# Expert blocks of a four-stage transformer kernel: 128-row bias operand, earlier weight splits, prefix sums for the counts, another row order for the results

## The diff under test

Four things. (1) The selection and the split biases have 128 rows instead of 16, with zeros below. (2) The first weight's high copies (ScalarE) and low subtractions (GpSimd) are made inside the attention, one expert a pair of batches; half of the second weight's high copies and three of its subtractions come before the routing. (3) VectorE makes prefix sums over the 8 tiles, and two matmuls give counts and totals, in both routings. (4) Results are stored at row partition x 8 + tile instead of tile x 128 + partition.

```diff
-            sp.dma_start(ypair[:].rearrange("p a i d -> p (a i) d"), ytab.rearrange("(c p) d -> p c d", p=P)).then_inc(in_y, 16)
+            sp.dma_start(ypair[:].rearrange("p a i d -> p a (i d)"), ytab.rearrange("(a p i) d -> p a (i d)", a=2, p=P)).then_inc(in_y, 16)
...
 (the same for ypair1 and ytab1; "token" becomes "place", p * TT + tile, in both routings)
...
             def split_biases():
                 pool.wait_ge(in_b, 16)
-                pool.tensor_copy(bsplit[:], biases[:]).then_inc(s_bias, 1)
+                rows16 = bsplit[0:2 * E, :]
+                pool.memset(bsplit[:].bitcast(F32), 0.0).then_inc(s_bias, 1)
                 pool.wait_ge(s_bias, 1)
+                pool.tensor_copy(rows16, biases[:]).then_inc(s_bias, 1)
...
+            def low_weights(e):
+                w, high, low = SPLIT1[0]
+                pool.wait_ge(s_wh, 2 * E + e + 1)
+                pool.tensor_tensor(low[:, e, :], w[:, e, :], high[:, e, :].bitcast(F32), ALU.subtract).then_inc(s_wl, 1)
...
                     pool.wait_ge(s_aseg, u + 1)
+                    low_weights(u)
                     for v in range(2):
...
             for m in range(H // SEG):
                 act.activation(wo4[:, m, :], la("woT"), ACT.Identity, scale=la("half_rows")[:, m:m + 1]).then_inc(s_wo4, 1)
+            act.wait_ge(in_w1[0], 16)
+            for e in range(E):
+                act.copy(w1s[:, e, :], w1_1[:, e, :]).then_inc(s_wh, 1)
             distances(0, range(SW))
...
             turned(3)
+            act.wait_ge(in_w1[1], 16)
+            for e in range(4):
+                act.copy(w2s[:, e, :], w2_1[:, e, :]).then_inc(s_wh, 1)
             act.copy(rows1[:, 1, :, 0:D], rows1[:, 0, :, 0:D]).then_inc(s_row1, 1)
             gating(1)
-            for m, (w, high, _low) in enumerate(SPLIT1):
-                act.wait_ge(in_w1[m], 16)
-                for e in range(E):
-                    act.copy(high[:, e, :], w[:, e, :]).then_inc(s_wh, 1)
+            for e in range(4, E):
+                act.copy(w2s[:, e, :], w2_1[:, e, :]).then_inc(s_wh, 1)
...
-                dve.tensor_tensor(tmp8[:], oh1[:], oh2[:], ALU.add).then_inc(s_oh, 1)
+                pad = TT // 2
+                link(dve.tensor_tensor(pre[0][:, pad:pad + TT, :], oh1[:], oh2[:], ALU.add))
+                link(dve.tensor_tensor(pre[1][:, pad:pad + TT, :], pre[0][:, pad:pad + TT, :], pre[0][:, pad - 1:pad + TT - 1, :], ALU.add))
+                link(dve.tensor_tensor(pre[2][:, pad:pad + TT, :], pre[1][:, pad:pad + TT, :], pre[1][:, pad - 2:pad + TT - 2, :], ALU.add))
+                dve.tensor_tensor(tmp9[:, 1:TT + 1, :], pre[2][:, pad:pad + TT, :], pre[2][:, pad - 4:pad + TT - 4, :],
+                                  ALU.add).then_inc(s_oh, 1)
...
             layernorm(3, xres, TT, rows1[:, 0, :, :])
+            split_second(range(3))
             route(1)
             experts_of_blocks()
-            split_weights()
+            split_second(range(3, E))
+            split_last()
...
-            def block_totals():
-                pe.wait_ge(s_oh, 2)
-                for i in range(TT):
-                    last = pe.matmul(ps[:, 5, 0:E], la("ones"), tmp8[:, i, :], start=(i == 0), stop=(i == TT - 1))
-                last.then_inc(s_tot, 1)
             def running_counts(n):
                 pe.wait_ge(s_oh, n + 1)
-                counts = tmp8[:].rearrange("p i e -> p (i e)")
-                pe.matmul(ps[:, 7, 0:TT * E], la("upto"), counts, start=True, stop=False)
-                for s in range(1, TT):
-                    last = pe.matmul(ps[:, 7, s * E:TT * E], la("ones"), counts[:, 0:(TT - s) * E], start=False,
-                                     stop=(s == TT - 1))
-                last.then_inc(s_cum, 1)
+                pe.matmul(ps[:, 7, 0:(TT + 1) * E], la("ones"), tmp9[:].rearrange("p i e -> p (i e)"), start=True, stop=False)
+                pe.matmul(ps[:, 7, 0:TT * E], la("upto"), pre[0][:, TT // 2:TT // 2 + TT, :].rearrange("p i e -> p (i e)"),
+                          start=False, stop=True).then_inc(s_cum, 1)
...
-                    pe.matmul(dst, sel[:, j:j + 1].to_broadcast([2 * E, P]), bsplit[:, m * F:(m + 1) * F], start=True, stop=False)
+                    pe.matmul(dst, sel[:, j:j + 1].to_broadcast([P, P]), bsplit[:, m * F:(m + 1) * F], start=True, stop=False)
...
-                pe.matmul(dst[:, 0:D], sel[:, j:j + 1].to_broadcast([2 * E, P]), bsplit[:, 2 * F:2 * F + D], start=False,
+                pe.matmul(dst[:, 0:D], sel[:, j:j + 1].to_broadcast([P, P]), bsplit[:, 2 * F:2 * F + D], start=False,
                           stop=True).then_inc(s_dn1, 1)
```

More of the change, by code:

```diff
@@ L57 @@
 WROW = 64
-BESIDE = 1376
 HOP = 12
@@ L86 @@
                      ("br1", E), ("b1_0", E * FC), ("point", HK), ("head", HK),
-                     ("token", TT), ("b2_0", E), ("slot_base", E), ("up_to_e", E * E), ("block", NB), ("expert_of_row", 1), ("odd_row", 1), ("one_even", 1), ("base", TT), ("hops", SW), ("segments", SEG), ("own_rows", H // SEG), ("half_rows", H // SEG)])
+                     ("token", TT), ("place", TT), ("b2_0", E), ("slot_base", E), ("up_to_e", E * E), ("block", NB), ("expert_of_row", 1), ("odd_row", 1), ("one_even", 1), ("base", TT), ("hops", SW), ("segments", SEG), ("own_rows", H // SEG), ("half_rows", H // SEG)])
 def xattn_ffn_kernel(nc, x_in, ctx_in, ctxT_in, mask_in, early_in, late_in, w1_0_in, w2_0_in, w1_1_in, w2_1_in, w3_1_in, biases_in, out):
@@ L120, in xattn_ffn_kernel @@
         w2_0l = sb("w2_0l", [P, E, FC, D], F32R)
-        mask = sb("mask", [4, S2 // 4], I32)
+        with ExitStack() as whole:
+            mask = whole.enter_context(nc.sbuf_tensor("mask", [4, S2 // 4], I32))
+        biases = sb("biases", [2 * E, 2 * F + D])
+        sb("beside_biases", [P, S2 // 4 - 2 * F - D])
         xres = sb("xres", [P, TT, D])
@@ L134, in xattn_ffn_kernel @@
         tmp8 = sb("tmp8", [P, TT, E])
+        tmp9 = sb("tmp9", [P, TT + 1, E])
+        pre = [sb(f"pre{k}", [P, TT // 2 + TT, E]) for k in range(3)]
         m1 = sb("m1", [P, TT])
@@ L201, in se @@
                 return experts.enter_context(nc.sbuf_tensor(name, shape, dt))
-            w1s, w2s = se("w1s", [P, E, F], F32R), se("w2s", [P, E, F], F32R)
+            w2s = se("w2s", [P, E, F], F32R)
             w3s = se("w3s", [P, E, FC, 2, D], F32R)
@@ L221, in xattn_ffn_kernel @@
             eid = se("eid", [1, NB], I32)
-            sel = se("sel", [2 * E, NB], F32R)
+            sel = se("sel", [P, NB], F32R)
         with ExitStack() as ranks:
@@ L249, in xattn_ffn_kernel @@
             wo4 = sn("wo4", [P, H // SEG, D])
-            biases = sn("biases", [2 * E, 2 * F + D])
-            sn("beside_blocks", [P, BESIDE])
-            bsplit = sn("bsplit", [2 * E, 2 * F + D], F32R)
+            w1s = sn("w1s", [P, E, F], F32R)
+            bsplit = sn("bsplit", [P, 2 * F + D], F32R)
         hatw = steps[:].rearrange("p (a n) -> p a n", a=2)
@@ L303, in xattn_ffn_kernel @@
             sem(n) for n in ("lg", "m12", "e2", "oh", "cum", "gate"))
-        s_row1, s_tot, s_x1T, s_x1h, s_x1l, s_hT, s_hh1, s_hl1, s_eid, s_sel, s_bias, s_x = (
-            sem(n) for n in ("rows1", "totals", "x1T", "x1h", "x1l", "hT", "hh1", "hl1", "eid", "sel", "biases_split", "x"))
+        s_row1, s_x1T, s_x1h, s_x1l, s_hT, s_hh1, s_hl1, s_eid, s_sel, s_bias, s_x = (
+            sem(n) for n in ("rows1", "x1T", "x1h", "x1l", "hT", "hh1", "hl1", "eid", "sel", "biases_split", "x"))
         in_b, s_up1, s_act1, s_h1, s_dn1, s_y1, s_yg1 = (sem(n) for n in ("in_b", "up1", "act1", "h1", "dn1", "y1", "yg1"))
@@ L502, in _ @@
             sp.wait_ge(s_ysent, 16 * (E * NSC + NB))
-            sp.dma_start(ypair1[:].rearrange("p a i d -> p (a i) d"), ytab1.rearrange("(c p) d -> p c d", p=P)).then_inc(in_y, 16)
+            sp.dma_start(ypair1[:].rearrange("p a i d -> p a (i d)"), ytab1.rearrange("(a p i) d -> p a (i d)", a=2, p=P)).then_inc(in_y, 16)
             for h in range(NH):
@@ L547, in split_biases @@
                 pool.wait_ge(in_b, 16)
-                pool.tensor_copy(bsplit[:], biases[:]).then_inc(s_bias, 1)
+                rows16 = bsplit[0:2 * E, :]
+                pool.memset(bsplit[:].bitcast(F32), 0.0).then_inc(s_bias, 1)
                 pool.wait_ge(s_bias, 1)
-                pool.tensor_tensor(biases[:], biases[:], bsplit[:].bitcast(F32), ALU.subtract).then_inc(s_bias, 1)
+                pool.tensor_copy(rows16, biases[:]).then_inc(s_bias, 1)
                 pool.wait_ge(s_bias, 2)
+                pool.tensor_tensor(biases[:], biases[:], rows16.bitcast(F32), ALU.subtract).then_inc(s_bias, 1)
+                pool.wait_ge(s_bias, 3)
                 odd = la("odd_row")[0:2 * E, :].to_broadcast([2 * E, 2 * F + D])
@@ L554, in split_biases @@
                 pool.tensor_tensor(biases[:], biases[:], odd, ALU.mult).then_inc(s_bias, 1)
-                pool.tensor_tensor(bsplit[:], bsplit[:].bitcast(F32), even, ALU.mult).then_inc(s_bias, 1)
```

(50 more changed lines are left out.)

## What the kernel has to compute

```python
x = x + cross_attention(layernorm(x), ctx)            # 1024 queries, 6404 keys, D = 128
x = x + sparse_ffn(layernorm(x))                      # 8 experts, top 2, capacity 320, gelu
x = x + deformable_attention(layernorm(x), ctx)       # 16 heads, 5 sampled positions each
# last stage (8 experts, top 2, F = 512):
logits = xt @ Wr + br
pr, idx = top_k(logits, 2);  w = softmax(pr)
y = sum over e of ((silu(xt @ W1[e] + b1[e]) * (xt @ W2[e] + b2[e])) @ W3[e] + b3[e]) * cw[:, e]
x = x + y
```

## The kernel as it stood

| | |
|---|---|
| median of 3 runs (lowest, highest) | 686.89 us (684.55, 689.52) |
| the profiled execution's own time | 687.07 us |
| its span in the profile | 684.7 us |
| PE busy | 460.2 us (67%) |
| DVE busy | 450.0 us (66%) |
| ACT busy | 301.2 us (44%) |
| POOL busy | 351.4 us (51%) |
| chain that ended last | PE 51%, DVE 24%, issue 8%, POOL 6%, DMA 6%, ACT 4% |

### Its profile

One profiled execution on the slowest core, in us unless ns is written; L12 is line 12 of the kernel. 1 busy time (PEld: TensorE's weight loads), 2 busy tenths in 40 slices (PEclk: granted clock), 3 DMA queues, 4 the chain that ended last, 5 costly groups with the idle time before them and its releaser, 6 DMA issues.

```text
span 684.7 us, 11223 instructions
## 1 busy us (share of the span) xinstructions
PE 460.2 (67%) x3878; PEld 354.1 (52%) x3878; DVE 450.0 (66%) x867; ACT 301.2 (44%) x637; POOL 351.4 (51%) x233
## 2 busy tenths in 40 slices
PE   4659999999999510991312356676570059999990
PEld 3437888767786510891212245555460036667660
DVE  4797999888998560792457899999549003444441
ACT  3605555665776330561126765631263012333330
POOL 3795777776998054176106777768008711212221
PEclk9988999999999555996555555555555557999995
DMA  8908200000002102501933011111000130000003
GB/s 326 302 8 230 40 1 0 1 0 1 0 1 67 57 30 61 180 23 32 305 25 35 21 33 35 32 35 36 9 1 0 51 101 7 8 16 13 13 9 92
DMA packets 56313, 38.33 MB, mean 56 GB/s; under 512 B 24759, under 2 KB 46737, under 8 KB 55870
## 3 DMA queue, kind: packets, MB, share of 16 engines
q1 hardware_dynamic: 53582, 32.90, 17.8%
q0 software_dynamic: 2528, 3.95, 1.8%
q10 hardware_dynamic: 144, 0.72, 0.3%
HBM read 28.16 MB, written 10.51 MB: 56 GB/s over the span
## 4 chain that ended last, share of the span: by engine, by line
PE 51%; DVE 24%; issue 8%; POOL 6%; DMA 6%; ACT 4%; SPq 0%; POOLq 0%; DVEq 0%; ACTq 0%
PE ps L1561 11%; PE ps L1562 9%; PE ps L1563 9%; DVE att L1328 4%; DVE mx L967 4%; PE ps L1754 3%; DVE ps L1340 3%; PE ps L1732 3%; POOL block_rows L534 2%; PE ps L1590 2%; POOL chosen_rows L522 2%; PE ps L1741 2%; POOL steps L638 1%; PE ps L1544 1%; DVE ps L1346 1%
## 5 line engine op out<-in xcount | busy, mean ns | idle before, releaser
L611 POOL TENSOR_TENSOR pTl<-pT,pTh 128x512 fp32r<-128x512 f32 (+1 forms) x102 | 130.7, 1295 | 38.4 <-ACT pTh L727 23.3
L726 ACT ACTIVATE pT<-ps 128x512 f32<-128x512 f32 (+1 forms) x102 | 61.3, 600 | 58.9 <-DVE ps L1027 56.0
L541 POOL DMA_INDIRECT block_results<-yrow,xg x23 | 22.4, 975 | 99.0 <-DVE yrow L1191 99.0
L638 POOL TENSOR_TENSOR steps<-hat,aseg 128x2080 f32<-128x2080 f32 x15 | 69.0, 4606 | 6.3 <-DVE att L1328 5.7
L1039 DVE TENSOR_TENSOR ps<-ps,pT 128x512 f32<-128x512 f32 x100 | 69.0, 690 | 0.4
L967 DVE TENSOR_REDUCE mx<-ps 128x1 f32<-128x512 f32 (+2 forms) x64 | 60.6, 971 | 10.3 <-PE ps L1590 10.2
L727 ACT ACTIVATE pTh<-ps 128x512 fp32r<-128x512 f32 (+1 forms) x102 | 61.1, 599 | 0.0
L1027 DVE TENSOR_TENSOR ps<-ps,nmB 128x512 f32<-128x512 f32 x76 | 52.9, 695 | 9.7 <-PE ps L1563 6.4
L534 POOL DMA_INDIRECT block_rows<-rows,slot x16 | 30.1, 1880 | 41.1 <-DVE slot L1146 36.5
L1180 DVE TENSOR_TENSOR h<-ps,sg 128x512 f32<-128x512 f32 x23 | 15.9, 692 | 50.3 <-PE ps L1563 50.3
L1561 PE MATMUL ps<-pTl,ctxNh 128*128 128x512 f32 (+1 forms) x102 | 40.9, 401 | 2.6 <-POOL pTl L611 2.5
(11 more groups left out here) (278 smaller groups left out, 1235.2 us busy)
## 6 DMA issues: line engine op xcount, KB each, us to landing
w<-in_w SPq DMA_DIRECT2D x3, 2048.0 KB, 8.9
vwin<-window_values SPq DMA_DIRECT2D x128, 26.0 KB
ctxT<-in_ctxT SPq DMA_DIRECT2D x3, 1024.0 KB, 10.3
block_rows<-blank SPq DMA_DIRECT2D x1, 1495.0 KB, 14.5
chosen_rows<-blank SPq DMA_DIRECT2D x1, 1440.0 KB, 6.5
xg<-chosen_rows SPq DMA_DIRECT2D x8, 144.0 KB, 2.2
expert_rows<-blank SPq DMA_DIRECT2D x1, 1024.0 KB, 9.5
late<-in_late SPq DMA_DIRECT2D x1, 906.0 KB, 12.5
```

The costliest lines, as they stand in the source:

```text
L611: pool.tensor_tensor(pTl[0:n, j % NPB, :], pT[0:n, j % NPB, :], pTh[0:n, j % NPB, :].bitcast(F32), ALU.subtract).then_inc(s_pl, 1)
L638: pool.tensor_tensor(*weighted(g), ALU.mult).then_inc(s_hw, 1)
L726: act.activation(pT[0:n, j % NPB, :], ps[0:n, j % 3, :], ACT.Exp).then_inc(s_p, 1)
```

## A guess before measuring

The prediction took TensorE to bound the expert blocks. Its terms, 22 (blocks) + 11 (routing to blocks) + 1 (first routing) + 2 (result loads) - 2 (attention) = 34 us, gave 653 us, range 644 to 668.

## Measured

Faster: a run takes 7.4% less time than it did.

| | before | changed |
|---|---|---|
| median | 685.72 us (684.37 to 689.52, 4 runs) | 635.15 us (634.50 to 637.19, 4 runs) |
| ratio | 1 | 0.9259 (95% interval 0.9214 to 0.9305) |
| profiled execution: own time, span | 687.07, 684.7 us | 634.66, 632.5 us |
| PE busy | 460.2 us (67%) | 421.3 us (67%) |
| DVE busy | 450.0 us (66%) | 448.6 us (71%) |

Four marks in the two timelines divide the 52.2 us between the spans: the first logits operation of the second routing on VectorE, the release of GpSimd's first row transfer (the slots are there), TensorE's transposing matmul of the first block's rows (the turn), and the issue of the last block's results.

A forecast was written before the change was run, and what follows sets the result against it.

The forecast's parts named there:

- 11 for the stretch between routing and blocks: Between second routing and blocks: fewer splits behind the slots (6.7 us less) and cheaper counts (about 4 us less), together 11 us.
- 1 for the first routing: First routing: the change to totals and counts gives 1 us there.
- The blocks' term, 22 us: Expert blocks at the end: 128-row bias matmuls remove TensorE's issue gaps, 0.95 us on 23 blocks, near 22 us.
- The down projection's bias matmul: In each expert block: its 16-row operand adds some 0.3 us in the same way as the other bias matmuls.
- blocked by VectorE's 24 splits: Ahead of the blocks: GpSimd's first indirect transfer lasts 15.41 us because VectorE's weight splits block it.
- only 13 stay, so 6.7 us less: Behind the slots: 11 fewer VectorE splits at 0.61 us each shorten the wait by 6.7 us.
- Counts by two matmuls: Second routing: 30 matmul records become two matmuls, for three small VectorE additions more; about 4 us less.
- Result loads: Two result loads of 6.2 us on the chain move longer contiguous pieces: 1 us less each.
- Attention: Eight subtractions of about 1.3 us on GpSimd mostly fit into its waits for VectorE; 2 us back.

## Review

### Why the prediction was wrong in size, and right in the main mechanism

The forecast was 653 us, 34 us less, from 22 for the blocks, 11 for the stretch between routing and blocks, 1 for the first routing, 2 for the result loads, less 2 in the attention. 50.6 us were gained (685.72 to 635.15 us), outside the range of 644 to 668. The stretches below are of the two profiled executions, whose spans differ by 52.2 us; runs with a part of the change are set against the kernel before measured anew beside them (687.06 us).

**Main cause of the outcome.** The bias matmuls of 128 rows are the largest part: put alone into the kernel before, they took it from 687.06 to 655.90 us, 31.2 us; put back to 16 rows in the changed kernel, they cost 34 us (669.11 against 635.15 us). Around a 16-row matmul TensorE lost time on both sides, with no wait for data: 0.32 us into it, 0.42 to the next and 0.34 to the one after, where rows of equal height follow at 0.24. With 64 rows in the changed kernel it was the same, 4.52 us a block against 3.42. The Trainium skill (TensorEngine Tiling (Array Packing), Key Properties) says that changing the tiling mode drains TensorE; the gaps at 16 and at 64 rows agree with it, if a matmul of so few rows between others of 128 is such a change, which no run here shows by itself. The second largest part, 12.9 us ahead of the blocks, came mostly from waits that the changed kernel has between VectorE's weight splits: alone in the kernel before, such waits took it from 687.06 to 674.48 us.

**The blocks' term, 22 us, was mis-sized; it measured 30.7.** Two parts were missed. First, the forecast took 0.95 us off a block and the traces show 1.12 (4.54 to 3.42), 3.9 us over 23 blocks. The down projection's bias matmul was put at some 0.3 us and gave 0.49: from the last product of a block to the first bias matmul of the next it took 0.72 us before and 0.23 changed. The two others gave 0.62 together; by the forecast's own gaps (0.42, 0.34 and 0.32 against 0.24, twice) they made 0.72, and with 0.3 the sum is 1.02, not the 0.95 that it used.

Second, the granted clock was left out, a term put at nothing. Ahead of both kernels' blocks TensorE had been idle and stood at 1.2 GHz. Before, it ran some 20 us of blocks before it was granted 2.4 GHz; changed, some 6.8 us. To this go the about 5 us of the 30.7 that 1.12 us a block leaves over. Runs with nearly the same 4.52 to 4.54 us a block bear this out: with the clock rising 11, 19, 20 and 27 us into the blocks, the 23 blocks took 113.2, 116.2, 116.8 and 119.5 us, some 0.4 us for each microsecond at the lower clock. What decides is the rows, not the shorter pause: in the four runs with 128 rows the clock rose 5 to 7 us into the blocks, behind 40.7 us of idle TensorE (128 rows alone in the kernel before) as behind 28.6 (the changed kernel); in the three with 16 rows it rose 19 to 27 us into them, behind 40.5 us (the kernel before) as behind 28.5 and 28.7. Why it came at 19 us in one and at 27 in another with the same rows stays open. A busy time of 4.00 us in a stretch of 4 us hides the gaps; the count beside it (9 matmuls before, 11 in the changed kernel, both at 1.2 GHz) shows them.

**Sending the rows to the table: that GpSimd's first indirect transfer was "blocked by VectorE's 24 splits" (the subtractions that make the weights' low parts) was right, "only 13 stay, so 6.7 us less" was the wrong step.** From the slots to the first block 12.9 us were gained (38.2 to 25.3). The prediction counted splits and overlooked that the new ones go through a helper that waits for each to end. With the 13 splits back to back the stretch took 31.8 us, 6.5 less than before, which is the forecast's number; with the waits it took 25.3. And with the waits alone in the kernel before, all 24 splits in place, the first transfer fell from 15.41 to 1.57 us and the kernel from 687.06 to 674.48 us, although each split took 0.72 instead of 0.61 us. Once the waits are there, the number matters little: with eight splits taken from GpSimd and put back behind the slots this stretch took 26.2 us instead of 25.3, the attention was about 1.3 us shorter, and the kernel took 634.95 us against 635.15. The early low splits of the first weight brought no time that can be measured. The three of the second weight, and ScalarE's early copies, were not put back.

The Trainium skill (SBUF — State Buffer, Who interferes with whom) says that a VectorE instruction with two SBUF inputs contends with a GpSimd instruction that reads SBUF. The splits have two SBUF inputs, and that the transfer is held while they run agrees. The Trainium skill infers in the same section that such a subtraction does not stall a transfer whose descriptors GpSimd makes; here one was held for 15.41 us beside 24 splits and for 8.79 beside 13, to 0.9 us behind the last, and the measurement decides. How it comes to be held over the whole run of them stays open: that waits between them free it is shown, but in the first routing 16 such subtractions without waits did not hold the transfers (1.30 to 1.50 us each).

**Counts by two matmuls: right.** 4 us was forecast for the second routing; from its first operation to the first row transfer it took 8.62 us instead of 12.66. (The matmul records there were 32, two for each of 16 matmuls, not 30; the two new matmuls have four.) For the first routing 1 us was forecast; its first transfer came 2.5 us earlier (244.93 to 242.40), of which 0.85 had been there at the logits (234.63 to 233.78), ahead of what the change touches, so 1.7.

**Result loads: right mechanism, too small.** 1 us each was forecast for the longer contiguous pieces; 6.33 became 4.93 and 6.22 became 4.86 us, 1.4 each, 2.8 for 2. The row order was not tried alone, but in every run made from the kernel before both loads took 6.19 to 6.45 us, and in every one from the changed kernel 4.78 to 5.01.

**Attention: right in direction, too large.** 2 us back was forecast; from the landing of the window positions (356.71, changed 352.79) to the last residual addition (494.92, changed 491.79) it grew by 0.8 us, from 138.2 to 139.0. Part of it is visible: the one product that VectorE makes itself there took 6.69 instead of 5.48 us.

The terms as measured add up: 30.7 + 12.9 + 4.0 + 1.5 at the end + 3.1 ahead of the second routing = 52.2 us of span. The last three together are 8.6 us, where 4 for the counts, 1 for the first routing and 2 for the loads, less 2 for the attention, made 5; of the rest, 0.85 us lay ahead of what the change touches. The blocks (8.7 us) and the waits between splits (about 6 us) hold most of the miss.

### What to carry to other kernels

In a stream of matmuls that TensorE alone bounds, look at the starts, not at the busy share: a small operand with 16 or 64 rows between ones of 128 showed as starts 0.32 and 0.42 us apart instead of 0.24. Padding it with zeros to 128 rows took 1.12 us off 4.54 us a block, and the clock rose 13 to 16 us sooner than with 16 rows before. When a GpSimd transfer stands beside a run of VectorE instructions, compare its length with the end of that run; if it ends just behind it, try a wait between the VectorE instructions before moving work elsewhere. That is worth a try and no rule: in this kernel's first routing such a run only slowed the transfers. A diff that changes several things also changes how instructions are chained: read that as a part of its own.

### What the runs showed of the hardware that was not expected

- Back-to-back VectorE subtractions of 128x512 (two SBUF inputs, 0.61 us apart) held an indirect GpSimd transfer for 15.41 us (24 of them) and 8.79 us (13); with a wait between them (0.72 us apart) the same transfer took 1.57 us and the following ones came 1.45 us apart, against 1.28 with VectorE idle. In the first routing, 16 such subtractions 0.60 us apart without such waits slowed the transfers only to starts 1.60 to 1.81 us apart, in both kernels. Why these got through is open; it wasn't tried.

The first routing's transfers in GpSimd's timeline of the kernel before:

```profile
244.93 1.30 POOL L522 DMA_INDIRECT chosen_rows<-rows,slot  x1 [24.11 <-issue]
246.53 1.35 POOL L522 DMA_INDIRECT chosen_rows<-rows,slot  x1 [0.30 <-issue]
248.19 1.49 POOL L522 DMA_INDIRECT chosen_rows<-rows,slot  x1 [0.30 <-issue]
```

- The rise from 1.2 to 2.4 GHz came 4.7 to 7.1 us into the blocks with bias matmuls of 128 rows (four runs), about 11 us with 64 rows (one run), and 19, 20 and 27 us with 16 rows (three runs), with TensorE shown busy from the first blocks on in each.
